# Matmuls without use put into two of TensorE's pauses: in the third period, and behind the shared experts

## The chip, the core and the metric

The kernel runs on one core of a Trainium2 chip. The core has five engines with queues of their own, which wait for each other through semaphores: TensorE (PE in the rows; matmuls, with weight loads as PEld), VectorE (DVE), ScalarE (ACT), GpSimd (POOL) and SyncE (SP, which issues DMAs). TensorE's clock has two levels, 1.2 and 2.4 GHz; the profile shows the share that was granted, 0.5 or 1.0. The metric is the device time of one execution in microseconds (us).

## The reference, cut to what matters

One transformer block on x of 4 x 1024 x 128, all in fp32: a modulated layer norm, gated linear attention with 16 heads of width 8, a second modulated layer norm, and a mixture of experts with two shared experts and the best two of eight routed ones.

```
h = _layernorm(x) * (1 + ca) + sa
x = x + ga * _L0_attn_ref(h, ...)      # q, k, v, f; S = exp(f) * S + k v; o = q S; gate, norm, Wo
h = _layernorm(x) * (1 + cb) + sb
x = x + gb * _L0_ffn_ref(h, ...)       # shared experts + top 2 of 8 by router logits, softmax weights
```

Each expert is `silu(x @ w1.T) * (x @ w3.T) @ w2.T` with 256 hidden units. The change adds nothing to what is computed.

## The kernel before

The 4096 tokens are cut into 8 blocks of 512 (NB = 8), four tiles of 128 each. Every engine's program is written out by hand as a list of steps; there is no scheduler. On TensorE the list is `first_period()`, then `period(i)` for i = 1 to 7, then `drain()`, then a loop over 72 tiles of routed rows, then eight sums.

Period i is a mix of three stages on different blocks. Block i runs through attention: `spread(i, v)` for v = 0 to 7 sends v's columns to all places in a bank of PSUM (two matmuls, lines 557 and 558), VectorE multiplies the bank (`update`, line 1388) and scans it (line 1401), GpSimd multiplies by q (line 1138). `spread` of v waits for the scan of v - 2, since there are only two banks. Block i + 1 is projected (`project`, lines 492 to 494, three matmuls each) and its norms are transposed (`transpose_rn`, line 548). Block i - 2 has its second normalisation (ScalarE, line 934), is transposed (`transpose_x2`, line 617), goes through the router (`logits`, line 629, and `positions`, lines 650 to 654) and the shared experts (`up`, also lines 492 to 494; ScalarE's silu, line 970; VectorE's `product`, line 1528; `down`, line 683). "The third period" is i = 2: there `transpose_x2(0, ...)` is the first of its kind.

The last step of `drain()` is `down(7)`, the shared experts' second product of the last block. ScalarE copies it (`take_shared`, line 980) and counts up `s_shared`. VectorE has meanwhile made the table that says which expert each of the 72 tiles belongs to (lines 1366 to 1376) and counts up `s_table`. TensorE waits for both, in this order, before the loop: `s_shared` since the loop reuses the bank, `s_table` since the expert's number is read from the table.

In the loop, for each tile: SyncE loads 128 rows (line 471, a ring of 12), TensorE transposes them (`rows_T`, line 798, waits for the load), ScalarE copies the result (line 1081), TensorE multiplies by the expert's weights, which VectorE has copied into place (`first`, line 806), ScalarE and VectorE make the hidden values, TensorE does the second product (`second`, line 819), ScalarE copies it and GpSimd scatters the rows (line 1271). SyncE loads into a slot again when its scatter has landed. Behind the loop seven matmuls without use (KEEP = 7, lines 835 to 837) run while the last scatters land and the rows are loaded again for the sums (line 849).

Of the kernel before, what the change touches and what calls it, by code (L numbers as in the profile page):

```python
# [38 lines left out]
NT = TB // P  # L39
# [3 lines left out]
def wait(eng, sem, value):  # L43

    if isinstance(value, int) and value <= 0:
        return
    eng.wait_ge(sem, value)
# [36 lines left out]
DIAG_LATE, KEEP = 4, 7  # L84


def build(nc, x, cmod, attw, wg12, w13T, w2T, bias, consts, ids, tiles, pads, H, out):
# [27 lines left out]
    with ExitStack() as ctx:  # L115
        def sb(name, shape, dt=F32):
            return ctx.enter_context(nc.sbuf_tensor(name, shape, dt))
# [11 lines left out]
        ident, head_ones, center, before, ones, mean_col, expert_no, keep, region = \  # L129
# [36 lines left out]
        xall = sb("xall", [P, NB * NT, P])  # L166
# [92 lines left out]
        ff = [ctx.enter_context(nc.psum_tensor(f"ff{n}", [P, TB], F32)) for n in range(4)]  # L259
        ybank = ctx.enter_context(nc.psum_tensor("ybank", [P, TB], F32))  # L260
        at = [ctx.enter_context(nc.psum_tensor(f"at{n}", [P, TB], F32)) for n in range(2)]
# [112 lines left out]
        def on(f, b, *a):  # L374

            if 0 <= b < NB:
                f(b, *a)
# [5 lines left out]
        def scans(b, v):  # L383

            return HD // 2 * b + v // 2 + 1
# [103 lines left out]
        def _(pe):  # L489
# [100 lines left out]
            def means(b, chains, routed):  # L590
# [14 lines left out]
                                    start=True, stop=True)  # L605
                ins.then_inc(s_var, 1)

            def transpose_x2(b, residuals):
                bank = at[1] if b == NB - 1 else bbank
                wait(pe, s_xn2, b + 1)  # L610
                if b < NB - 1:
                    wait(pe, s_x2, residuals)
                    wait(pe, s_hrow, b)
                else:
                    wait(pe, s_scan[1], scans(b, HD - 1))
                for t in range(NT):
                    ins = pe.transpose(bank[:, t * P:(t + 1) * P], xn2[:, t, :], ident[:, :])
                ins.then_inc(s_t2, 1)
# [106 lines left out]
            def period(i):  # L725
                on(spread, i, 0)
                on(up, i - 3, 2)
                on(project, i + 1, 0)
                on(spread, i, 1)
                on(spread, i, 2)  # L730
                on(project, i + 1, 1)
                on(gather, i - 1, 1)
                on(k_norms, i + 1)
                on(up, i - 3, 3)
                on(spread, i, 3)
                on(means, i - 1, i + 1, i - 2)
                on(project_out, i - 1, i - 2)
                on(spread, i, 4)
                on(project, i + 1, 2)
                on(down, i - 3)  # L740
                on(spread, i, 5)
                on(transpose_x2, i - 2, i)
                on(project, i + 1, 3)
                on(logits, i - 2)
                on(spread, i, 6)
                on(spread, i, 7)
                on(up, i - 2, 0)
                on(project, i + 1, 4)
                on(positions, i - 2)
                on(transpose_rn, i + 1)  # L750
                on(up, i - 2, 1)
                on(transpose_back, i - 2)
                on(transpose_x1, i + 2)
                on(gather, i, 0)

            def drain():
                a, b, c = NB - 3, NB - 2, NB - 1
                transpose_x2(b, b + 1)
                up(a, 2)
                gather(c, 1)  # L760
                logits(b)
                transpose_back(b)
                means(c, 0, 0)
                project_out(c, 0)
                positions(b)
                up(a, 3)
                down(a)
                up(b, 0)
                up(b, 1)
                transpose_x2(c, 0)  # L770
                up(b, 2)
                logits(c)
                transpose_back(c)
                up(b, 3)
                positions(c)
                up(c, 0)
                up(c, 1)
                down(b)
                up(c, 2)
                up(c, 3)  # L780
                down(c)

            first_period()
            for i in range(1, NB):
                period(i)
            drain()


            pe.wait_ge(s_shared, NB)
            pe.wait_ge(s_table, 1)  # L790
            w_2 = w2_sb[:, NSH:, :, :].rearrange("p e c n -> p (e c n)")
            experts = []
# [40 lines left out]
                rows_T(0, u)  # L833
            turns(pe, body)

            for _ in range(KEEP):
                pe.matmul(at[0][:, :], ident[:, :], xall[:, 0:NT, :].rearrange("p t n -> p (t n)"), start=True, stop=True)

            for b in range(NB):

# [948 lines left out]
```

## Time and profile before

| | |
|---|---|
| median of 3 runs | 486.03 us |
| the runs | 483.35, 486.03, 487.23 us |
| the profiled execution | 483.06 us, span 481.1 us, mean granted clock 0.912 |
| TensorE matmuls busy | 390.2 us (81%) |
| VectorE busy | 324.1 us (67%) |
| GpSimd busy | 265.0 us (55%) |
| ScalarE busy | 192.7 us (40%) |

The span runs from the first to the last instruction of one profiled execution, and the times in the rows are counted from its start. Busy shares are means over stages with different limits: in the periods TensorE and VectorE take turns in waiting for each other, in the routed loop TensorE leads, at the end it is the sums. In a row of the timeline the bracket is the idle time of that engine just before, and what ended it. An fp32 matmul leaves two records.

### The profile page before, as it was taken

The page shows a single profiled execution, that of the slowest core. Times are in us where ns is not written, and L with a number is a line of the kernel's source. Part 1 is how long each engine was busy: PE and PEld are TensorE (multiplying, and loading weights), DVE is VectorE, ACT ScalarE, POOL GpSimd, SP SyncE. Part 2 cuts the span into 40 slices and gives each one's busy share as a digit, 9 for nine tenths or more (in the row PEclk, how much of TensorE's full clock was granted, in tenths as well). Part 3 has the DMA queues.
Part 4 walks back from the last instruction along what each step waited for, and adds up shares of the span by engine and source line. Part 5 has one row for each costly group of instructions (what it writes and reads, how often), then busy time and mean ns, then how long its engine had stood idle before and what let it go on. Part 6 is the DMA issues. An engine that isn't in the chain of part 4 may idle for free. (4 is left out here: it accounts for less than half of the span.)

```text
span 481.1 us, 8614 instructions
## 1 busy us (share of the span) xinstructions
PE 390.2 (81%) x2474; PEld 319.0 (66%) x2474; DVE 324.1 (67%) x918; ACT 192.7 (40%) x500; POOL 265.0 (55%) x276
## 2 busy tenths in 40 slices
PE   2865753878989999999997788859988989889685
PEld 2542442356666876768676577759987988889385
DVE  4779698697996999999998763525434445343425
ACT  4353222342545365544513415124434444443710
POOL 0145332435797887878787574723555656556400
PEclk9997595896998999999997869979999999999978
DMA  9900000000010000001000001322232222321196
GB/s 246 383 1 0 0 1 0 1 0 1 7 33 8 24 22 12 28 7 35 12 23 23 23 33 35 77 50 66 75 85 78 74 83 73 84 68 56 55 307 191
DMA packets 33119, 28.63 MB, mean 60 GB/s; under 512 B 4378, under 2 KB 29986, under 8 KB 32802
## 3 DMA queue, kind: packets, MB, share of 16 engines
q1 hardware_dynamic: 28722, 19.14, 14.1%
q0 software_dynamic: 4352, 8.95, 5.6%
q8 instruction: 21, 0.34, 0.3%
q14 instruction: 24, 0.20, 0.1%
HBM read 17.03 MB, written 12.10 MB: 61 GB/s over the span
## 5 line engine op out<-in xcount | busy, mean ns | idle before, releaser
L1271 POOL DMA_INDIRECT y_dram<-S x72 | 72.5, 1007 | 56.0 <-ACT S L1093 40.5
L1138 POOL TENSOR_TENSOR qS<-S,qT 128x512 f32<-128x512 f32 x56 | 74.9, 1339 | 27.3 <-DVE S L1401 26.1
L1664 DVE TENSOR_TENSOR decay<-ff,S 128x256 f32<-128x256 f32 x72 | 30.5, 423 | 73.1 <-ACT S L1087 56.8
L1160 POOL DMA_INDIRECT h_dram<-h,target_i x56 | 56.1, 1001 | 15.4 <-issue 14.7
L1388 DVE TENSOR_TENSOR at<-at,khat 128x512 f32<-128x512 f32 x64 | 44.2, 691 | 12.7 <-PE at L558 12.2
L1087 ACT ACTIVATE S<-ff 128x256 f32<-128x256 f32 x72 | 27.9, 387 | 60.9 <-PE ff L806 54.7
L557 PE MATMUL at<-vT_hi,spread_v 128*128 128x512 f32 x64 | 33.1, 517 | 23.7 <-DVE S L1401 23.1
L806 PE MATMUL ff<-vT,qS 128*128 128x128 f32 x288 | 39.1, 279 | 6.5 <-ACT vT L1081 6.4
L806 PE MATMUL ff<-vT,gate 128*128 128x128 f32 x288 | 39.0, 278 | 4.1 <-ACT vT L1081 4.1
L1401 DVE TENSOR_TENSOR_SCAN S<-decay,S,at 128x512 f32<-128x512 f32 x32 | 40.7, 1273 | 0.6
L806 PEld LDWEIGHTS ff<-vT,qS 128*128 128x128 f32 x288 | 35.0, 192 | 8.7 <-ACT vT L1081 8.3
L557 PEld LDWEIGHTS at<-vT_hi,spread_v 128*128 128x128 f32 x64 | 13.5, 212 | 39.7 <-DVE S L1401 32.2
L1401 DVE TENSOR_TENSOR_SCAN S<-decay,at 128x512 f32<-128x512 f32 x32 | 38.7, 1213 | 0.6
L806 PEld LDWEIGHTS ff<-vT,gate 128*128 128x128 f32 x288 | 35.0, 192 | 5.7 <-ACT vT L1081 5.5
L970 ACT ACTIVATE work<-ff 128x512 f32<-128x512 f32 x32 | 19.0, 595 | 43.5 <-PE ff L494 40.2
L1528 DVE TENSOR_TENSOR work<-ff,work 128x512 f32<-128x512 f32 x28 | 19.3, 689 | 18.0 <-ACT work L970 17.8
L492 PE MATMUL ff<-h2T_hi,w_hi 128*128 128x512 f32 x64 | 29.3, 457 | 2.3 <-issue 2.0
L558 PE MATMUL at<-vT_lo,spread_v 128*128 128x512 f32 x64 | 27.6, 431 | 0.0
L493 PE MATMUL ff<-h2T_lo,w_hi 128*128 128x512 f32 x64 | 27.5, 430 | 0.0
L494 PE MATMUL ff<-h2T_hi,w_lo 128*128 128x512 f32 x64 | 27.4, 428 | 0.0
L683 PEld LDWEIGHTS ff<-w_gain,work 128*128 128x128 f32 x192 | 25.2, 213 | 2.8 <-DVE work L1528 2.4
L683 PE MATMUL ff<-w_gain,work 128*128 128x128 f32 x192 | 25.4, 297 | 1.7 <-DVE work L1528 1.7
(262 smaller groups left out, 932.4 us busy)
## 6 DMA issues: line engine op xcount, KB each, us to landing
S<-h_dram SPq DMA_DIRECT2D x72, 64.5 KB
xall<-in_x SPq DMA_DIRECT2D x8, 256.0 KB, 5.4
w_all<-in_w13T SPq DMA_DIRECT2D x1, 2048.0 KB, 11.9
w_all<-y_dram SPq DMA_DIRECT2D x8, 256.0 KB, 4.2
y_second<-y_dram SPq DMA_DIRECT2D x8, 256.0 KB, 5.2
out<-xall SPq DMA_DIRECT2D x8, 256.0 KB, 2.5
w_sb<-in_w2T SPq DMA_DIRECT2D x1, 1280.0 KB, 7.0
y_dram<-S POOLq DMA_INDIRECT x72
```

The costliest lines, as they stand in the source:

```text
L492: pe.matmul(dst, w_hi, h_hi, start=True, stop=False)
L557: pe.matmul(at[half(v)][:, :], spread_v[:, v, :], vT_hi[:, :], start=True, stop=False)
L558: pe.matmul(at[half(v)][:, :], spread_v[:, v, :], vT_lo[:, :], start=False, stop=True).then_inc(s_vb, 1)
L683: ins = pe.matmul(down_bank(b)[:, t * P:(t + 1) * P], hidden(b, n)[:, t * P:(t + 1) * P], w2_gain[:, b // BPB, n, :], start=(n == 0), stop ...
L806: ins = pe.matmul(ff[u % RING][:, c * P:(c + 1) * P], stage[u % RING][:, c * P:(c + 1) * P], t_h[:, u % RING, :], start=True, stop=True)
L1087: act.activation(t_silu[:, u % 2, :], ff[u % RING][:, 0:HID], ACT.Silu).then_inc(s_tsilu, 1)
L1138: pool.tensor_tensor(qS[:, v, :], S[:, v, :], qT[:, b % 2, :], ALU.mult).then_inc(s_qS, 1)
L1160: pool.indirect_dma_start(out=h_dram[:, :], out_offset=bass.IndirectOffsetOnAxis(ap=target_i[:, b % 2, k, t:t + 1], axis=0), in_=token_row ...
L1271: pool.indirect_dma_start(out=y_dram[:, :], out_offset=bass.IndirectOffsetOnAxis(ap=rows[:, u, P:P + 1].bitcast(I32), axis=0), in_=y_sb[:, ...
L1388: dve.tensor_tensor(at[half(v)][:, :], at[half(v)][:, :], khat[:, b % 2, :], ALU.mult).then_inc(s_upd[half(v)], 1)
L1401: dve.tensor_tensor_scan(S[:, v, :], decay[:, b % 2, :], at[half(v)][:, :], before_it, ALU.mult, ALU.add) \
L1664: dve.tensor_tensor(t_G[:, u % RING, :], ff[u % RING][:, HID:2 * HID], t_silu[:, u % 2, :], ALU.mult) \
```

## The change

The matmul without use becomes a helper, `keep_busy(bank, n)`, with n matmuls of the identity matrix by the first four tiles of x into a bank that nobody reads before it is written again. The seven that there were call it, unchanged. Two calls are new: three matmuls in the third period ahead of `transpose_x2`, into `ff[1]`, and four behind the wait for `s_shared` and ahead of the wait for `s_table`, into `ff[3]`.

```diff
+            def keep_busy(bank, n):
+
+                for _ in range(n):
+                    pe.matmul(bank[:, :], ident[:, :], xall[:, 0:NT, :].rearrange("p t n -> p (t n)"), start=True, stop=True)
+
             def transpose_x2(b, residuals):
...
                 on(spread, i, 5)
+                if i == 2:
+                    keep_busy(ff[1], 3)
                 on(transpose_x2, i - 2, i)
...
             pe.wait_ge(s_shared, NB)
+            keep_busy(ff[3], 4)
             pe.wait_ge(s_table, 1)
...
-            for _ in range(KEEP):
-                pe.matmul(at[0][:, :], ident[:, :], xall[:, 0:NT, :].rearrange("p t n -> p (t n)"), start=True, stop=True)
+            keep_busy(at[0], KEEP)
```

TensorE's program around the first place, before (line numbers of before; `at` is the bank of a spread, `consts_sb` holds the identity matrix):

```order
L557 MATMUL at<-vT_hi,spread_v 128x512
L558 MATMUL at<-vT_lo,spread_v 128x512
L617 MATMUL ff<-consts_sb,xn 128x128 x4
L492 MATMUL ff<-hT_hi,watt_hi 128x512
L493 MATMUL ff<-hT_lo,watt_hi 128x512
L494 MATMUL ff<-hT_hi,watt_lo 128x512
L629 MATMUL ybank<-attw_sb,work 128x8 x4
```

and of the change, where lines behind the helper are five higher:

```order
L557 MATMUL at<-vT_hi,spread_v 128x512
L558 MATMUL at<-vT_lo,spread_v 128x512
L611 MATMUL ff<-xall,consts_sb 128x512 x3
L622 MATMUL ff<-consts_sb,xn 128x128 x4
L492 MATMUL ff<-hT_hi,watt_hi 128x512
L493 MATMUL ff<-hT_lo,watt_hi 128x512
L494 MATMUL ff<-hT_hi,watt_lo 128x512
L634 MATMUL ybank<-attw_sb,work 128x8 x4
```

The three new matmuls stand between the second matmul of a spread and the four transposes, and carry no wait of their own.

TensorE's program between the shared experts and the routed loop, before, with the semaphores waited for:

```order
L683 MATMUL ff<-w_gain,qT 128x128 x2
L683 MATMUL ff<-w_gain,decay 128x128 x2
L798 MATMUL at<-consts_sb,S 128x128 [waits s_trow0,s_table,s_shared]
L798 MATMUL at<-consts_sb,S 128x128 [waits s_trow1]
L806 MATMUL ff<-vT,qS 128x128 [waits s_staged,s_th]
L806 MATMUL ff<-vT,qS 128x128 x3
```

and of the change:

```order
L688 MATMUL ff<-w_gain,qT 128x128 x2
L688 MATMUL ff<-w_gain,decay 128x128 x2
L611 MATMUL ff<-xall,consts_sb 128x512 [waits s_shared]
L611 MATMUL ff<-xall,consts_sb 128x512 x3
L806 MATMUL at<-consts_sb,S 128x128 [waits s_trow0,s_table]
L806 MATMUL at<-consts_sb,S 128x128 [waits s_trow1]
L814 MATMUL ff<-vT,qS 128x128 [waits s_staged,s_th]
```

The wait for `s_shared` moves from the first transpose of token rows to the first of the four new matmuls; the transpose keeps its waits for the rows and the table and stands behind all four. The other engines' programs stay as they are.

## Rows read from the trace of the kernel before

**Rows 1.** The page, parts 1 and 2: span, and granted clock in 40 slices.
```profile
span 481.1 us, 8614 instructions
PEclk9997595896998999999997869979999999999978
```

**Rows 2.** Chain that ended last (start, us, what): into the loop, and the sums.
```profile
316.77 5.90 PE ff L683 x32
322.69 0.60 ACT work L980
323.34 0.34 PE at L798
324.04 1.16 PE ff L806 x8
...
458.90 17.19 PE ff L849 x128
```

**Rows 3.** Timeline of all engines (start, us, engine, line): table's last step, row loads.
```profile
309.17 0.29 DVE L1376 SCALAR_TENSOR_TENSOR tile_row<-tiles_sb,tile_sum 1x72 int32<-1x72 f32 x1
...
316.20 15.89 SPq L471 DMA_DIRECT2D S<-h_dram  x13
```

**Rows 4.** Timeline of TensorE in the third period; in brackets idle time before and releaser.
```profile
100.56 0.39 PE L558 MATMUL at<-vT_lo,spread_v 128*128 128x512 f32 x1
104.12 0.66 PE L617 MATMUL ff<-consts_sb,xn 128*128 128x128 f32 x4 [3.17 <-ACT xn L934]
...
105.64 1.53 PE L629 MATMUL ybank<-attw_sb,work 128*128 128x8 f32 x8 [0.17 <-ACT work L944]
...
107.59 0.63 PE L558 MATMUL at<-vT_lo,spread_v 128*128 128x512 f32 x1
110.37 0.80 PE L557 MATMUL at<-vT_hi,spread_v 128*128 128x512 f32 x1 [2.15 <-DVE S L1401]
110.97 0.63 PE L558 MATMUL at<-vT_lo,spread_v 128*128 128x512 f32 x1
111.39 0.63 PE L492 MATMUL ff<-h2T_hi,w_hi 128*128 128x512 f32 x1
```

**Rows 5.** TensorE by stretches: length, busy (records), granted clock, DMA share, GB/s.
```profile
104.00:106.00 2.00, 1.71 (x11) 1.00 0.00 0
106.00:107.00 1.00, 1.00 (x7) 0.53 0.00 0
...
116.00:117.00 1.00, 1.00 (x9) 0.85 0.00 0
...
269.00:270.00 1.00, 0.00 (x0) 0.95 0.00 0
...
321.00:322.00 1.00, 1.00 (x10) 0.95 0.03 10
```

**Rows 6.** Timeline of VectorE in the third period: its waits for TensorE's results.
```profile
114.89 0.69 DVE L1528 TENSOR_TENSOR work<-ff,work 128x512 f32<-128x512 f32 x1 [1.02 <-ACT work L970]
...
117.68 0.69 DVE L1451 TENSOR_TENSOR khat<-ff,kT 128x512 f32<-128x512 f32 x1 [0.97 <-PE ff L548]
...
119.69 0.69 DVE L1528 TENSOR_TENSOR work<-ff,work 128x512 f32<-128x512 f32 x1 [0.56 <-ACT work L970]
```

**Rows 7.** Timeline of TensorE behind the routed loop: the seven matmuls without use.
```profile
448.82 6.17 PE L837 MATMUL at<-xall,consts_sb 128*128 128x512 f32 x14
```

**Rows 8.** Timeline of TensorE around 270 us.
```profile
266.40 1.07 PE L573 MATMUL obank<-qS,gather_v 128*32 128x512 f32 x8
270.11 1.12 PE L617 MATMUL ff<-consts_sb,xn 128*128 128x128 f32 x4 [2.64 <-ACT xn L934]
...
274.55 1.06 PE L629 MATMUL ybank<-attw_sb,work 128*128 128x8 f32 x8
```

**Rows 9.** Waits in the loop and SyncE's: who waited for whom, us, times, longest.
```profile
PE ff L806 <- ACT vT L1081: 10.5, 16, 1.2
...
SPq L471 <- DMA y_dram<-S: 8.7, 9, 3.2
```

## The prediction

> **What bounds the kernel now.** I began with the page: the span is 481.1 us, and the row of the granted TensorE clock stands at 9 or more in most slices but has dips [rows 1]. The change touches TensorE alone, so the question is what TensorE's two pauses are worth: what ends them, who waits behind them, and at which clock the work after them runs.
>
> The chain that ended last, in order of time, gives the second pause a place on the path. The shared experts' last down products run from 316.77 us for 5.90 us, ScalarE copies the result for 0.60 us, and the transpose of the first token rows starts at 323.34, with nothing between [rows 2]. From there the chain is TensorE's matmuls of the routed loop and, after it, the sums at 458.90 [rows 2]. So this pause lies on the path that sets the end, and it is over when ScalarE's copy is done. The table of tiles, for which the program waits at the same place, was written at 309.17, 14 us earlier, and the loads of rows had been issued since 316.20 [rows 3].
>
> The chain can't be followed back beyond 251 us, so what the third period is worth has to be read from TensorE's and VectorE's own rows there. TensorE stops after the spread that begins at 100.56 and goes on at 104.12 with the four transposes of the second normalised block, for which it waited 3.17 us [rows 4]. It then does three matmuls of a projection, eight short matmuls of the router (105.64) and one pair of spreads (the second of it at 107.59), stands still for 2.15 us until VectorE's scan is done (110.37), and only then meets its long dense stretch (110.37, 110.97, 111.39 and on) [rows 4]. The granted clock falls at about 106 us, 2 us after the first pause is over, and comes back at about 116.3 [rows 5]. Thus the dense stretch runs at 1.2 GHz, and VectorE waits for its results: 1.02 us for the first hidden product, 0.97 us for the transposed norms, 0.56 us for the second product [rows 6].
>
> **The change, part by part.** Each added call is an fp32 matmul of 512 columns, the same as the seven that the kernel already runs before the sums. Those leave 14 records, two for each, over 6.17 us at full clock: 0.44 us a record, 0.88 us a matmul [rows 7].
>
> First place, third period: 3 x 0.88 = 2.6 us. TensorE gets there at 100.95 and is done at about 103.6; the transposes can't start before 104.12, since ScalarE's normalised rows come then [rows 4]. The pause hides it with 0.5 us to spare: cost nothing. Were the clock at its lower level, the three would take twice as long, to 106.2, and all that follows would be 2.1 us late; the next pause of 2.15 us (before 110.37, ended by VectorE and not by TensorE's own work) takes that up, so nothing still [rows 4]. Nobody else uses this bank then, and no other engine gets an instruction.
>
> What does it give? Its only possible gain is the clock. The upper bound is that the clock stays at 2.4 GHz through to 116 us; then VectorE's three waits go, 1.02 + 0.97 + 0.56 = 2.55 us, and the later periods begin that much earlier. The lower bound is nothing. I take nothing, because the filled pause isn't the last one ahead of the dense stretch. At full clock the eight router matmuls take 1.06 us rather than 1.53 and the spread's pair ends at about 107.3 rather than 108.2, while the scan that releases the next spread still ends at 110.37 on VectorE's own time [rows 4, 8]. So the second pause grows to about 3.1 us. For a pause like that the trace has a nearer row: at 266.40 to 267.5 TensorE ends a dense stretch at full clock, pauses for 2.64 us, and the clock is down at about 269.9, before the pause is over [rows 5, 8]. The pause here is longer, and what lies ahead of it (short matmuls, one pair of spreads) is thinner. So I expect the clock to fall at about 109 instead of 106, in a stretch in which TensorE has nothing to do, and the matmuls from 110.37 to about 116 to run at 1.2 GHz as now. Moving the fall by 3 us over work that nobody waits for is worth 0.
>
> The Trainium skill ("TensorE: Matmul & The Clock Gate", section "Why this matters for your kernels") advises to leave no long idle gap between bursts of matmuls, or the engine goes back to half rate. By it, filling the longest pause here would keep the clock and give the upper bound. The trace agrees that a pause brings the clock down, but its 2.64 us row shows a shorter pause doing so than the one that stays open.
>
> Second place, behind the wait for the shared experts: 4 x 0.88 = 3.5 us. The wait itself ends at 323.30 as before, so these matmuls begin where the first token-row transpose began. The engine is in order, hence the transposes, ScalarE's copies of them, the first expert's matmuls and everything in the loop come 3.5 us later. The pause that they were to fill, for the table, doesn't exist in this trace: the table has been there for 14 us [rows 3]. What could hide the delay? Not the clock: it is back at full at about 321.1, 2 us ahead [rows 5]. Not the row loads: TensorE's named wait in the loop is for ScalarE's copies, 10.5 us in 16 pieces, and the loads themselves wait for the loop's own stores, 8.7 us [rows 9], which come later by the same amount. Not the tail: it hangs on the last store and then on the sums. Bounds: 0 (the loop makes it up) to 7.0 us (the same four at the lower clock). I take 3.5, the row at full clock being the one nearest to the place.
>
> Sum: 0 + 3.5 = 3.5 us. On the profiled execution, 483.06 us (a span of 481.1 and 2 us around it), that is 486.6. The median of the three runs shown is 486.03, 3 us over the profiled one, and the runs go from 483.35 to 487.23; on the median it is 489.5, which is 0.7% more.
>
> **The rivals.**
> A: as above, 489.5.
> B: the clock holds in the third period. For it: the first pause is longer than the second was, and the fall comes only after it. Against it: the 2.64 us pause. Both parts then count: 3.5 - 2.55 = +0.95, 487.0 us.
> C, the other side, not slower: the routed loop absorbs the late start. It takes 125 us for 72 tiles (323.34 to 448.82) [rows 2, 7] and isn't solid TensorE work: there are those 10.5 us of waits. If their true cause is something that runs on while TensorE does the four matmuls (row loads get 3.5 us further ahead), then the start is free and the time is 486.0. It decides as soon as the waits fall by 3.5 us. Against it: the releaser named is ScalarE, which itself waits for TensorE.
> D, slower: the four matmuls of the second place find the lower clock. The clock came back 4.3 us after TensorE resumed at 316.77, but 5.9 us after it resumed at 110.37 [rows 4, 5]. By the longer delay it is back at 322.7, still 0.6 us ahead; only if it took over 6.5 us would part of the four run at half speed. At the worst another 3.5 us, 493.0.
>
> **How the numbers follow.** A 0.68, B 0.12, C 0.11, D 0.09. The likeliest is A: 489.5 us. Around it lies the spread of the runs, 2 to 3 us. The range takes A with that spread, B, and the upper half of D's cost: 486.0 to 491.8; C lies on its lower edge and counts half. A measurement of this kernel tells about 1% (4.9 us) from no change. Slower by over that needs more than 490.9: most of D and the upper tail of A, 0.20. Faster by over 1% would need below 481.2, which no case gives; B and C with a lucky pair of medians leave 0.03. Within 1%: 0.77. My forecast is thus a loss that is real but too small for that bound.
>
> **What the profile of the changed kernel would show.** In the third period: six records of the added matmuls between 100.9 and 103.6 and the transposes at 104.1 as before (cost 0); the clock row full past 106 and down by 111, with VectorE's waits of about 1.0, 1.0 and 0.6 us still there (A) or gone, and the clock full through 116 (B). At the routed loop: eight records of 0.44 us behind ScalarE's copy, the first token-row transpose about 4.2 us after the end of the last down product instead of 0.7, and the loop from its first transpose to its last store as long as now (A) or 3 us shorter (C); records of about 0.9 us there would be D. I am wrong if the table turns out to arrive later than the shared experts, or if the time falls below 485.

## The result and the profile after

| | before | changed |
|---|---|---|
| median of 22 runs each, one chip | 484.06 us | 487.56 us |
| lowest and highest | 481.11, 490.49 us | 482.83, 493.89 us |
| ratio | | 1.0059, 95% interval 1.0031 to 1.0087 |
| the profiled execution | 483.06 us, span 481.1 | 490.85 us, span 488.8 |
| mean granted clock | 0.912 | 0.916 |

The change costs 0.59%, by the interval 1.5 to 4.2 us, in the middle 2.9 us: a loss that is real, and less than 1%. The ratio is of fast runs alone, without 8 of the changed kernel's 22 that lie more than 1.5% above its fastest; the medians of all 22 differ by 3.50 us. The profiled execution of the changed kernel is one of its longest (490.85 us against a median of 487.56), so its whole span must not be held against that of before; its stages are read one by one.

The page of the changed kernel, span and granted clock in 40 slices, answers to [rows 1]. The tenth slice, 110 to 122 us, in which the dense stretch of the third period lies, stands at 5 (6 before):

```profile
span 488.8 us, 8642 instructions
PEclk9996685895998999999997879979999999999989
```

**The first place.** TensorE's timeline in the third period, as in [rows 4] (start, us, engine, line; in brackets idle time before and what ended it). Behind the helper, line numbers are five to eight higher than before:

```profile
100.60 0.39 PE L558 MATMUL at<-vT_lo,spread_v 128*128 128x512 f32 x1
100.83 2.74 PE L611 MATMUL ff<-xall,consts_sb 128*128 128x512 f32 x6
104.16 0.66 PE L622 MATMUL ff<-consts_sb,xn 128*128 128x128 f32 x4 [0.59 <-ACT xn L941]
...
105.68 1.06 PE L634 MATMUL ybank<-attw_sb,work 128*128 128x8 f32 x8 [0.17 <-ACT work L951]
...
106.91 0.40 PE L558 MATMUL at<-vT_lo,spread_v 128*128 128x512 f32 x1
110.42 0.80 PE L557 MATMUL at<-vT_hi,spread_v 128*128 128x512 f32 x1 [3.11 <-DVE S L1408]
```

The six records lie inside the pause and the transposes begin at 104.16, 0.04 us later than before. The router's matmuls take 1.06 us instead of 1.53, and the pause behind them has grown from 2.15 to 3.11 us. The dense stretch still begins at 110.4, and its first matmul still lasts 0.80 us.

TensorE by stretches, as in [rows 5] (stretch, length, busy time and records, granted clock, DMA share, GB/s):

```profile
106.00:107.00 1.00, 1.00 (x9) 1.00 0.00 0
109.00:110.00 1.00, 0.00 (x0) 0.84 0.00 0
111.00:116.00 5.00, 5.00 (x16) 0.50 0.01 3
116.00:123.00 7.00, 7.00 (x29) 0.50 0.00 0
123.00:124.00 1.00, 1.00 (x9) 0.83 0.00 0
```

The clock is full past 106, falls while TensorE stands still (109 to 110), is at its lower level, 1.2 GHz, through the whole dense stretch, and comes back at about 123.3; in the profiled execution of before it was back at 116.3. VectorE's three waits answer to [rows 6]:

```profile
114.94 0.69 DVE L1535 TENSOR_TENSOR work<-ff,work 128x512 f32<-128x512 f32 x1 [1.02 <-ACT work L977]
...
118.83 0.69 DVE L1458 TENSOR_TENSOR khat<-ff,kT 128x512 f32<-128x512 f32 x1 [2.07 <-PE ff L548]
...
122.02 0.69 DVE L1535 TENSOR_TENSOR work<-ff,work 128x512 f32<-128x512 f32 x1 [1.74 <-ACT work L977]
```

The first has stayed the same, 1.02 us; the other two are longer by the later return of the clock. Whether the change is to blame for that, an experiment has to tell (the 24 matmuls, below).

**The second place.** TensorE's timeline between the shared experts and the loop, where the chain in [rows 2] had 0.69 us of copy and nothing else:

```profile
325.92 0.61 PE L688 MATMUL ff<-w_gain,decay 128*128 128x128 f32 x4
327.22 3.70 PE L611 MATMUL ff<-xall,consts_sb 128*128 128x512 f32 x8 [0.69 <-ACT work L987]
330.75 0.38 PE L806 MATMUL at<-consts_sb,S 128*128 128x128 f32 x2
```

The last down product ends at 326.53 (325.92 + 0.61), the first transpose of token rows begins at 330.75: 4.22 us instead of 0.69, so 3.53 us have been put in, 0.88 us a matmul. The transpose waits for nothing of its own any more, and the table is old:

```profile
313.09 0.29 DVE L1383 SCALAR_TENSOR_TENSOR tile_row<-tiles_sb,tile_sum 1x72 int32<-1x72 f32 x1
```

It was written 14 us before TensorE got here, as in [rows 3]. The waits of TensorE, from 320 us to the end of the loop, answer to [rows 9] (who waited for whom, us, times, longest). The wait for ScalarE's copies is 13.8 us in 19 pieces instead of 10.5 in 16, so the late start was not taken out of it. The second row is the wait ahead of the last down product:

```profile
PE ff L814 <- ACT vT L1088: 13.8, 19, 1.3
PE ff L688 <- DVE decay L1535: 5.4, 1, 5.4
```

The seven matmuls behind the loop, as in [rows 7], begin 126.96 us after the first transpose of token rows (before: 448.82 - 323.34 = 125.5) and still last 6.17 us:

```profile
457.71 6.17 PE L611 MATMUL at<-xall,consts_sb 128*128 128x512 f32 x14
```

### The profile page after: what moved, and what is told of

Its sections match the earlier page's. It is cut to its first block and busy times, and to the rows that moved or that the text cites. A ratio compares the mean times of both kernels' runs of the same rounds, so it can differ in the third digit from the quotient of the medians.

```text
span 488.8 us, 8642 instructions
## 1 busy us (share of the span) xinstructions
PE 397.6 (81%) x2488; PEld 322.2 (66%) x2488; DVE 322.9 (66%) x918; ACT 192.0 (39%) x500; POOL 264.8 (54%) x276
## 3 DMA queue, kind: packets, MB, share of 16 engines
q1 hardware_dynamic: 28722, 19.14, 13.7%
```

## The experiments

My theory was the prediction's: the second place costs 0.88 us a matmul on the path, the first is worth nothing. The rivals were that the clock held in the third period pays (B), that the loop absorbs the start (C), and that the four run at half clock (D). The kernels ran in three groups, each with the kernel before on the same chip. In the first group are the first place alone, four, eight and both pauses; in the second are 24, the second pause alone, five ahead of the down product, and these with both pauses; in the third are both pauses and the second pause alone again, and five with the second pause. The median of the kernel before was 482.57, 485.82 and 484.54 us in them, so times are only compared within a group. All microseconds of gain or loss below are the ratio and its interval times that median. Each diff is against the changed kernel.

The stages in the table are read from the timelines of the profiled executions, in us: the third period from its first spread to the first spread of block 3 (32.19 before: 88.63 to 120.82), the part of it from its eighth spread on (10.45 before, from 110.37; "to block 3"), from there to the first spread of block 4, the last down product, the gap from its end to the first row transpose, and the loop from there to the seven matmuls. The rows for the first two, before:

```profile
88.63 0.65 PE L557 MATMUL at<-vT_hi,spread_v 128*128 128x512 f32 x1
...
120.82 0.50 PE L557 MATMUL at<-vT_hi,spread_v 128*128 128x512 f32 x1
```

| kernel | ratio | third period | to block 3 | to block 4 | down | gap | loop |
|---|---|---|---|---|---|---|---|
| before | 1 | 32.19 | 10.45 | 31.75 | 5.89 | 0.69 | 125.5 |
| changed | 1.0059 | 35.59 | 13.71 | 31.84 | 5.67 | 4.22 | 127.0 |
| first place alone | 0.9992 | 33.68 | 9.29 | 30.31 | 6.51 | 0.69 | 125.6 |
| four matmuls alone | 1.0061 | 33.61 | 9.76 | 34.57 | 5.86 | 4.22 | 126.7 |
| eight | 1.0121 | 31.87 | 9.33 | 30.28 | 6.09 | 7.66 | 123.1 |
| twenty-four | 1.0399 | 35.51 | 13.67 | 31.87 | 5.38 | 21.39 | 125.8 |
| both pauses of the third period | 0.9985, 0.9994 | 29.84, 29.83 | 7.74, 7.73 | 31.86, 31.85 | 5.47, 5.34 | 0.69 | 123.4, 126.3 |
| its second pause alone | 0.9899, 0.9989 | 32.12, 32.16 | 8.40, 8.41 | 31.85, 31.84 | 5.65, 5.66 | 0.69 | 124.8, 126.2 |
| five ahead of the down product | 0.9924 | 33.53 | 9.69 | 30.33 | 3.84 | 0.69 | 127.8 |
| these and both pauses | 0.9919 | 29.84 | 7.74 | 31.85 | 3.84 | 0.69 | 126.6 |
| these and the second pause | 0.9923 | 30.49 | 8.03 | 30.27 | 3.84 | 0.69 | 124.9 |

**The first place alone.**

```diff
             pe.wait_ge(s_shared, NB)
-            keep_busy(ff[3], 4)
             pe.wait_ge(s_table, 1)
```

> Only the three matmuls of the third period; the four behind the shared experts are left out. My theory (the clock falls one step later, in the second pause, and the dense stretch from 110.4 us runs at the lower clock as before): the time of before, within 1 us either way; in the profile the six records lie between 100.8 and 103.6, the transposes start at 104.1 as before, the fall of the clock comes between 107 and 111 instead of by 106. Rival B (the clock holds): 2.5 us faster than before, full clock from 104 to 116. Rival (the three cost something): the transposes later than 104.2, slower by as much.

Measured: 481.34 us, ratio 0.9992 (0.9949 to 1.0035), -0.4 us (-2.5 to +1.7). Three matmuls in the pause cost nothing and give nothing that can be told. Its timeline and stretches have the pause of 3.10 us, with the fall of the clock right behind it, at 112.1 (foreseen between 107 and 111):

```profile
111.56 0.50 PE L557 MATMUL at<-vT_hi,spread_v 128*128 128x512 f32 x1 [3.10 <-DVE S L1407]
```

```profile
111.00:112.00 1.00, 0.44 (x2) 1.00 0.00 0
112.00:116.00 4.00, 4.00 (x14) 0.57 0.01 4
116.00:123.00 7.00, 7.00 (x46) 1.00 0.00 0
```

The clock is back at 115.5, eight microseconds earlier than in the changed kernel, with the same three matmuls in the same place. The period as a whole is no shorter (33.68 us), since the clock was also at its lower level twice ahead of the first pause, from 91.6 to 95.0 and from 98.4 to 101.8.

**The four matmuls alone.**

```diff
-                if i == 2:
-                    keep_busy(ff[1], 3)
...
             keep_busy(ff[3], 4)
```

> Only the four matmuls behind the wait for the shared experts; the three of the third period are left out. My theory (they stand on the path): slower by 3.5 us, 4.2 us from the end of the last down product to the first transpose of token rows instead of 0.7, and the loop from there to its last store as long as before. Rival C (the loop makes it up): the time of before, the loop 3.5 us shorter. Rival D: 7 us slower, eight records of 0.85 us.

Measured: 485.72 us, ratio 1.0061 (1.0018 to 1.0103), +2.9 us (+0.9 to +5.0). That is the whole of the change's 1.0059. The chain that ended last (start, us, what) runs through them:

```profile
318.60 5.87 PE ff L688 x32
...
324.49 0.61 ACT work L985
...
325.14 3.70 PE ff L611 x8
328.84 0.12 PE at L804
```

**Eight, and twenty-four.** These measure the price of one on the path, and put rival C to the test: with 24 matmuls, the loads of rows get 21 us further ahead of TensorE.

```diff
-                if i == 2:
-                    keep_busy(ff[1], 3)
...
-            keep_busy(ff[3], 4)
+            keep_busy(ff[3], 8)
```

The other kernel has 24 in place of 8.

> The four matmuls behind the wait for the shared experts made eight, the three of the third period left out. My theory: 7.0 us slower than before, twice the cost of four, 7.7 us from the end of the last down product to the first transpose of token rows. Rival C (the loop absorbs what is done meanwhile): less than twice the cost of four, in the extreme nothing. If a part is absorbed, the cost of the second four tells how large it is.

> Twenty-four matmuls behind the wait for the shared experts, the three of the third period left out. If all of them stand on the path: 24 x 0.88 = 21.2 us slower than before. Four cost 2.9 us and eight 5.9 us so far, against 3.5 and 7.0 by the records; if the loop makes up a sixth of any delay, 17.6 us; if it makes up a fixed half microsecond to one, 20.2 to 20.7 us.

Measured: eight 488.72 us, ratio 1.0121 (1.0083 to 1.0158), +5.8 us (4.0 to 7.6); twenty-four 504.46 us, ratio 1.0399 (1.0356 to 1.0442), +19.4 us (17.3 to 21.5). The gaps in the profiles grew by 6.97 and 20.70 us, 0.87 and 0.86 us a matmul; the times by 0.73 and 0.81 us a matmul, and by 0.73 for the four. The gap's value lies inside each interval, the middle is a little lower each time. TensorE's waits in the loop behind the 24, from 320 us on:

```profile
PE ff L812 <- ACT vT L1086: 11.0, 17, 0.8
```

The wait for ScalarE is 11.0 us in 17 pieces, against 10.5 in 16 in [rows 9], after a head start of 21 us for the loads, and the loop is 125.8 us long against 125.5. Rival C falls: with 24 the waits and the loop do not shrink, and no interval leaves room for 3.5 us given back (at most 2.6, 3.0 and 3.4 us with four, eight and 24).

The kernel with 24 has none in the third period, and so shows what that period does without them in another execution of unchanged code:

```profile
110.34 0.79 PE L557 MATMUL at<-vT_hi,spread_v 128*128 128x512 f32 x1 [2.24 <-DVE S L1406]
```

```profile
106.00:107.00 1.00, 1.00 (x8) 0.56 0.00 0
...
116.00:122.00 6.00, 6.00 (x24) 0.50 0.00 0
123.00:124.00 1.00, 1.00 (x8) 0.90 0.00 0
```

```profile
114.86 0.69 DVE L1533 TENSOR_TENSOR work<-ff,work 128x512 f32<-128x512 f32 x1 [1.01 <-ACT work L975]
...
118.75 0.69 DVE L1456 TENSOR_TENSOR khat<-ff,kT 128x512 f32<-128x512 f32 x1 [2.07 <-PE ff L548]
...
121.94 0.69 DVE L1533 TENSOR_TENSOR work<-ff,work 128x512 f32<-128x512 f32 x1 [1.74 <-ACT work L975]
```

The clock falls at 106 as in the kernel before, and still comes back only at 123.2; VectorE's waits are 1.01, 2.07 and 1.74 us, those of the changed kernel to 0.01 us. So the late return, which makes the changed kernel's profile 3.3 us longer in this stretch, need not be the change's doing. It is one of several outcomes of the same code; whether the change makes it more frequent, one profile of each doesn't tell.

**Both pauses of the third period.** None behind the shared experts; the second call stands behind the period's seventh step of `spread`, ahead of the eighth.

```diff
                 on(spread, i, 6)
+                if i == 2:
+                    keep_busy(ff[1], 3)
...
-            keep_busy(ff[3], 4)
```

> The three matmuls of the third period stay, three more are put into the pause that follows (between the spreads of v = 6 and v = 7), and the four behind the shared experts are left out. My theory (the first pause alone can't keep the clock since the second one follows): with both filled the clock stays at 2.4 GHz from 104 through 116 us, VectorE's waits of 1.0, 1.0 and 0.6 us go, and the fourth period begins 2.5 us earlier: 1.5 to 2.5 us faster than before. Rival (the periods behind don't pass it on, or VectorE sets the pace there anyway): clock held, but the time of before. Rival (filling does not hold the clock): clock down at about 109 all the same, the time of before.

> The kernel of the run that filled both pauses of the third period (three matmuls after the table's last dispatch wait and three more after the period's last piece of spread; none behind the shared experts), on the same chip as the one with the second pause alone, because the two gave ratios of 0.9985 and 0.9899 in different sessions. Theory 1 (the stretch from spread(2, 7) to block 3 is what matters: 7.74 us with both pauses filled, 8.40 with the second alone, 10.45 before): both kernels gain about 2 us, ratio 0.995 to 0.997, and the one with both pauses is no slower than the other. Theory 2 (the three matmuls in the first pause cost something that the second pause's do not): this one stands at about 1.0 and the other at 0.99, again 4 us apart.

Measured: 481.2 us, ratio 0.9985 (0.9946 to 1.0023), and on another chip 483.14 us, ratio 0.9994 (0.9962 to 1.0027): -0.7 us (-2.6 to +1.1) and -0.3 us (-1.8 to +1.3). TensorE's timeline, its stretches and VectorE's timeline of the first of the two:

```profile
108.67 2.74 PE L611 MATMUL ff<-xall,consts_sb 128*128 128x512 f32 x6
111.94 0.50 PE L557 MATMUL at<-vT_hi,spread_v 128*128 128x512 f32 x1 [0.54 <-DVE S L1409]
```

```profile
111.00:116.00 5.00, 4.46 (x25) 1.00 0.01 3
116.00:123.00 7.00, 7.00 (x40) 1.00 0.01 2
142.00:143.00 1.00, 0.27 (x1) 1.00 0.05 17
143.00:146.00 3.00, 3.00 (x9) 0.52 0.06 22
```

```profile
115.47 0.69 DVE L1536 TENSOR_TENSOR work<-ff,work 128x512 f32<-128x512 f32 x1
...
117.21 0.67 DVE L1459 TENSOR_TENSOR khat<-ff,kT 128x512 f32<-128x512 f32 x1
...
118.55 0.69 DVE L1536 TENSOR_TENSOR work<-ff,work 128x512 f32<-128x512 f32 x1
```

This is rival B made to happen: the clock holds, all three waits of VectorE are gone, and the stretch takes 7.74 us instead of 10.45, a little over the 2.55 us that I had summed from the waits. Still the times allow at most 2.6 and 1.8 us of gain, and perhaps there is none; my 1.5 to 2.5 us is not shown. The profiles don't settle why. The clock falls at about 143 us in the fourth period, and the way to block 4 takes 31.86 us, but in the profile of the kernel before it is the same (a fall at 143.6, 31.75 us). What the profiles do show is how much untouched code varies. In the kernel with eight matmuls, none of them in the third period, the clock is back at 115.8 and then holds until 255: the third period and the way to block 4 take 31.87 + 30.28 = 62.15 us, against 29.84 + 31.86 = 61.70 with both pauses filled and 63.94 in the kernel before. With 24 matmuls, none here either, it is 67.38. Against the luckier execution filling gains half a microsecond, against the others 2 us and more. How often each comes, one profile of each kernel doesn't tell; the times say that the mean gain is under 2 or 3 us and may be nothing.

**The second pause alone.**

```diff
-                if i == 2:
-                    keep_busy(ff[1], 3)
...
                 on(spread, i, 6)
+                if i == 2:
+                    keep_busy(ff[1], 3)
...
-            keep_busy(ff[3], 4)
```

> Only the second pause of the third period is filled, with three matmuls; the first one is left open and the four behind the shared experts are left out. My theory (each of the two pauses brings the clock down by itself): the clock falls by about 106 as in the kernel before, the three run at the lower clock (5.3 us instead of 2.6, from 108.2 to 113.5) and hold up the spread of v = 7 by 3 us, unless the clock comes back meanwhile: 0 to 3 us slower than before. Rival (only the pause right ahead of the dense stretch counts): the clock is full from 110 on, 2 us faster than before.

> The kernel with three matmuls in the second pause of the third period alone, again. Theory 1: ratio 0.995 to 0.997, its first 0.9899 having been 2 us too low by the share of executions in which the clock came back early. Theory 2: 0.99 again, with the both-pauses kernel at 1.0.

Measured: first 480.81 us in 6 runs, ratio 0.9899 (0.9857 to 0.9941), then on another chip 482.46 us in 12 runs, ratio 0.9989 (0.9953 to 1.0024). The profiles of both are alike where the change is: the three matmuls run at the lower clock, 5.29 us for six records, the clock comes back with the dense stretch, at 111.1 and 113.1, and the stretch is 2 us shorter than before (8.40 and 8.41 us). But it also begins later, as I had expected: in the second of the two the scan that the spread waits for ends at 108.36 (107.14 + 1.22), and the spread, which stands behind the three matmuls, starts at 110.27. The third period as a whole takes 32.12 and 32.16 us against 32.19: what the earlier clock gives back the three matmuls have cost. So the profiles show no gain here at all, let alone one of 4.9 us, and the first ratio rests on 6 runs. The second was taken beside the both-pauses kernel on one chip (0.9994) and agrees with it; I go by that one. By it the 4 us of Theory 2 are not there, and the 2 us of Theory 1 are not shown. Why the first group gave more stays open. Timeline of TensorE and VectorE in the second of the two:

```profile
86.52 0.79 PE L557 MATMUL at<-vT_hi,spread_v 128*128 128x512 f32 x1
...
105.93 5.29 PE L611 MATMUL ff<-xall,consts_sb 128*128 128x512 f32 x6
107.14 1.22 DVE L1407 TENSOR_TENSOR_SCAN S<-decay,at 128x512 f32<-128x512 f32 x1
110.27 1.19 PE L557 MATMUL at<-vT_hi,spread_v 128*128 128x512 f32 x1
...
118.68 0.51 PE L557 MATMUL at<-vT_hi,spread_v 128*128 128x512 f32 x1
```

**Ahead of the down product.** Where is there a pause that the end waits for, with TensorE's dense work behind it? In front of the last down product: TensorE waits there for VectorE's product, 5.4 us in the changed kernel's waits above. In the kernel before the clock is back only at about 321.1 [rows 5], and the product takes 5.9 us from 316.77 on [rows 2]. Five matmuls were put there, and both calls of the change left out:

```diff
                 up(c, 3)
+                keep_busy(at[1], 5)
                 down(c)
```

> Both new calls are left out; instead five of the same matmuls stand ahead of the last down products of the shared experts, in the pause of 5.3 us in which TensorE waits for VectorE's last hidden product (311.5 to 316.8 in the kernel before). My theory (a call pays where the pause has dense work right behind it that the end waits for): the clock no longer falls at about 314, the last down products take 3.6 us instead of 5.9, so 2.3 us faster than before. Rival (the matmuls delay the down products): slower by what they overrun. Rival (the loop behind makes up any shift, rival C of the prediction): the time of before although the down products are shorter.

> Three matmuls in each of the two pauses of the third period, five ahead of the last down products, none behind the shared experts. If both gains are passed on they add up: 2.5 and 2.3 us, 4.8 us faster than before (1.0%). If the periods behind the third don't pass the gain on: 2.3 us. If nothing is passed on: the time of before.

> Three matmuls in the second pause of the third period and five ahead of the shared experts' last down product, none of the changed kernel's own two calls. If the two gains are of separate stretches (the second pause's 2 us, by 8.40 against 10.45, and the down product's 3.84 us against 5.9), they add: ratio about 0.988 to 0.990, 5 to 6 us under the kernel before, and 2 to 4 us under the one with the second pause alone. If the clock's return in the third period and the one ahead of the down product exclude one another (the five matmuls cost as much ahead of the product as the product gives back), it is no faster than the second pause alone.

Measured: alone 482.24 us, ratio 0.9924 (0.9893 to 0.9956), -3.7 us (-5.2 to -2.1); with both pauses of the third period 481.29 us, ratio 0.9919 (0.989 to 0.9947), -3.9 us (-5.3 to -2.6); with its second pause 480.09 us, ratio 0.9923 (0.9882 to 0.9964), -3.7 us (-5.7 to -1.7). By their ratios all three beat the kernel before and the changed one (1.0059), and the third period's matmuls add nothing that can be told from 0 (0.9919 and 0.9923 against 0.9924), so the sums of 4.8 and of 5 to 6 us that I had expected are not shown. The first two share their group with the second pause alone at 0.9899, which has no such matmuls, so that group by itself does not show that the five are the cause. The group of the last one does: there the second pause alone stood at 0.9989, and the five are worth 2 to 3 us (482.46 against 480.09 us). TensorE's timeline and stretches, of the five alone:

```profile
312.37 4.45 PE L611 MATMUL at<-xall,consts_sb 128*128 128x512 f32 x10
316.90 0.71 PE L688 MATMUL ff<-w_gain,qT 128*128 128x128 f32 x4
```

```profile
312.00:317.00 5.00, 4.92 (x14) 1.00 0.12 35
317.00:321.00 4.00, 3.74 (x32) 1.00 0.22 56
```

The clock doesn't fall, the five end at 316.82 and VectorE's product at 316.85, so they delay nothing, and the down product takes 3.84 us, 2.05 less; it is 3.84 in all three kernels with the five, and 5.34 to 6.51 in all others. The other 1 to 2 us of the measured gain have no place that the profiles show: the loops of the profiled executions differ by more than that, with or without the five (123.1 to 127.8 us).

## Why the prediction was right, point by point

- **Three matmuls in the third period, 0.** Right, in time and in mechanism. They lie in the pause (six records from 100.83 to 103.57, transposes at 104.16), alone they measure -0.4 us (-2.5 to +1.7), and the next pause was 3.11 us, foreseen as about 3.1. In it the clock fell, at 109.7, foreseen at about 109. The 2.64 us pause of [rows 8] was the right row to go by. The Trainium skill's rule ("TensorE: Matmul & The Clock Gate", section "Why this matters for your kernels"), no long idle gap between bursts, did not fail here, though the prediction took it to promise the upper bound: with the longest pause filled a gap of 3.11 us was left, and the clock fell in that. With both pauses filled, the trace agrees with the rule, the clock being full from 92 to 143 us.
- **Four matmuls behind the shared experts, 3.5 us on the path.** Right: 3.53 us in the profile, +2.9 us (0.9 to 5.0) alone. The eight records take 0.44 us each (3.53 us from 327.22 to the transpose), at full clock, so rival D didn't come. The loop is not shorter for it: 127.0 us in the changed kernel, 125.8 with 24 of them, 125.5 with none.
- **The sum, +3.5 us.** Measured +2.9 us (1.5 to 4.2) by the ratio, 3.50 by the medians. The middle of the ratio is 0.6 us lower, as it is by 0.6 to 1.3 us with four, eight and 24 alone; if there is a small term that I left out, it isn't told from 0 by these runs.
- **VectorE's waits of about 1.0, 1.0 and 0.6 us.** Half right. They are there, but two of them are 2.07 and 1.74 us. I had taken the clock's return at 116.3 for a property of the code; it was one of its outcomes, and the kernel with 24 shows the longer waits with the third period untouched. The predicted time didn't hang on it.
- **The upper bound, -2.55 us.** The stretch gave 2.71 us when the clock held, so the three waits were the right rows for that execution. As a gain in time it is not shown: both pauses filled measured -0.7 and -0.3 us, with 2.6 us as the most that the intervals allow. The waits that it removes are longer or shorter from one execution of the same code to the next.
- **The base.** 489.5 us stood on the median of the three runs shown, 486.03; over 22 runs the kernel before has 484.06, so the changed kernel's 487.56 lies 1.9 us lower than foreseen, all of it the base. The ratio foreseen, 1.007, is inside the measured interval.

## What to carry to other kernels

Ask of a filler matmul first whether the chain that ended last runs through the place: behind the last wait ahead of the loop each one cost its full 0.73 to 0.88 us, while the same kind ahead of the down product, inside a wait of 5.4 us for VectorE with dense work behind it, shortened that work by 2.05 us and the kernel by 2 to 4 us. Look up who comes last at the wait before filling "the pause": here the table had been ready for 14 us. Of several pauses in a row, filling one was not enough here: with the first alone filled the clock fell at the second, with the second alone it had fallen behind the first, and the matmuls, at the lower clock, held up the work that they were to help. And measure a stretch from a point ahead of what was put in, or its cost is not seen.

## What the runs showed of the hardware that I had not expected

The clock comes back after very different amounts of the same work. In the seven profiled executions with nothing in the third period's second pause, the dense stretch begins between 110.2 and 112.3 us, the clock is at its lower level in it, and it came back at 114.7, 115.2, 115.5, 115.8, 116.3, 123.2 and 123.3 us, with TensorE busy all the while, and that made the stretch 9.3 to 13.7 us long. A second fall at 142 to 147, in the fourth period, was there in some executions and not in others, and cost about 1.5 us (30.3 against 31.85), and once 4.3. The Trainium skill says the like of a kernel's start, that the number of matmuls at the lower clock differs from run to run (same page, section "What's actually happening"); here the trace shows it in the middle of a kernel. So one profile's clock pattern is a sample: 3 us of difference between two profiled spans can be this alone, and only many runs of both kernels on one chip tell a change's part.
